# Windowed attention beside a Fourier branch: position minus maximum is turned, the scores are multiplied a second time onto it, and every table of a turn's task slots is rewritten

## The chip, the cores and the metric

The kernel runs on the 8 cores of one Trainium2 chip. Each core handles 4 of the 32 images and nothing passes between the cores. The metric is device microseconds of the slowest core, as a median of runs.

## The reference, cut to what matters

The input is 32 images of 64 x 64 pixels with 32 channels. A group norm and a 3x3 convolution of signs come first (with a residual), then a second group norm whose output is split in two halves of 16 channels. One half goes through a Fourier transform, a change of amplitude and phase, and back. The other half is window attention, which is what the change touches:

```python
qkv = jnp.einsum('bnc,dc->bnd', xw, w_qkv) + b_qkv        # windows of 8x8 = 64 tokens
q, k, v = heads(q), heads(k), heads(v)                    # 4 heads of 4 channels
q = q * hc ** (-0.5)
sim = jnp.einsum('bhic,bhjc->bhij', q, k) + pos_emb
attn = jax.nn.softmax(sim, axis=-1)
out = jnp.einsum('bhij,bhjc->bhic', attn, v)
```

## The kernel before, in words

The attention of an image is cut into CH = 16 units. A unit has R = 4 pieces of 128 x 128 scores, together one PSUM bank of 128 x 512 (128 rows are two heads by 64 query tokens, 128 columns are two heads by 64 keys). Queries and keys are split in bf16 parts and laid out by blocks, so that a product of bf16 operands with 96 rows (`qk_op`) gives exact enough scores.

An image's other work (transposes, convolution, statistics, the Fourier transforms, the output) is cut into tasks. The function `turn(prev, cur, nxt, nx2)` exists once per engine. It walks the 16 units u of the current image. At each u it does that engine's part of the attention, and at named slots it runs tasks of four images: the output of the previous one, the spectrum of the current one, the forward transform of the next, the input and convolution of the one after. `run(side, u, i, task)` places a task: `first`, `side` and `last` say where in a step it stands, u which step. `at(a, b, c)` picks a for image 0, b for images 1 and 2, c for image 3 and the tail. Every engine executes strictly in this written order, and semaphores are the only other order. "Turn 0" to "turn 3" below are the four passes over 16 units. "Step" is one u.

The attention of a unit before the change:

- PE, at step u: `scores(u+1)` writes the bank `s_ps[(u+1) % 2]`: four f32 transposes lay the position bias (L655, which read `cs["pos"]`) and four bf16 products add the scores (L658). Then `turn_probs(u-2)`: four f32 transposes of the probabilities (L666) into the only bank `t_ps`. Then `weigh(u-3)`: eight small products with the values (L677) from `probT`.
- DVE (VectorE), at step u: `find_max(u)` reduces the bank to a maximum per row and head (L1292), and `less_max(u)` writes bank minus maximum into the SBUF ring `prob`, four deep (L1301). The bank is free for PE after it.
- ACT (ScalarE), at step u: `exps(u)` in place on `prob` (L898), then `take_turned(u-2)` copies `t_ps` to `probT` (L904).
- POOL (GpSimd) has no part in the attention of a unit. It does the third bf16 part of queries and keys (L1028, L1033), the phase (L1085 to L1095), the spectrum (L1102 on), squares and amplitudes (L1057 on), in a fixed order per turn.

SP issues almost all transfers. Queries and keys pass through memory (`qk_rows`) on the way to `qk_op`, which has two buffers, one per image parity.

## Time and profile before

| what | value |
|---|---|
| median of 3 runs | 249.35 us (248.89 to 249.99) |
| profiled execution, its time | 249.97 us |
| its span on the slowest core (core 6) | 248.2 us |
| spans of the eight cores | 244.3 to 248.2 us |
| mean granted TensorE clock | 0.95 to 0.99 |

The first row is what a change is measured against. The profiled execution is one run, and its span is the part from the first to the last instruction, so 1.8 us of its time lie outside. PE is the busiest engine, and DVE is close behind; the work of the 64 units starts at about 44 us, after a ramp, and ends at about 230 us, before a tail.

### The profile page before, as it was taken

Reading aid. Unit: us, or ns where it says so; the run is one execution under the profiler, and the core shown is the slowest. Engines: PE = TensorE matmul, PEld = TensorE weight load, DVE = VectorE, ACT = ScalarE, POOL = GpSimd, SP = SyncE. Lnnn points to the kernel's source line nnn. Section 1 sums busy time; section 2 is a strip of 40 time slices with the busy share of each in tenths; the row PEclk is TensorE's granted clock in tenths of the full one; section 3 lists DMA queues with packets and bytes.
Section 4 is the critical chain, followed back from the end, with each engine's and each line's share of the span. In section 5 each row is a group of like instructions: output and inputs, shape, how many; then the busy total and the mean of one; then the engine's idle time right before and its main releaser. Section 6 shows DMA issues by size and latency. Waiting matters only on the chain.

```text
span 248.2 us, 5721 instructions; the slowest of 8 cores (244.3 to 248.2 us)
## 1 busy us (share of the span) xinstructions
PE 214.6 (86%) x2187; PEld 161.3 (65%) x2187; DVE 192.9 (78%) x367; ACT 159.1 (64%) x287; POOL 102.3 (41%) x164
## 2 busy tenths in 40 slices
PE   5678795975997999999997999889998878999891
PEld 1433473664665888777775778678777756877671
DVE  1054697797578889999958699999788989867962
ACT  2246841678766759985734799846769895956500
POOL 0000054788618343595280256691863280420000
PEclk9999999799899799999997999999999999999997
DMA  4990279976899320301799131205994000003003
GB/s 91 258 289 0 66 188 202 235 119 193 232 216 200 63 36 0 95 36 44 227 219 229 52 42 46 85 4 191 228 218 131 3 0 1 3 0 88 3 0 85
DMA packets 24763, 27.39 MB, mean 110 GB/s; under 512 B 14048, under 2 KB 19552, under 8 KB 24736
## 3 DMA queue, kind: packets, MB, share of 16 engines
q1 hardware_dynamic: 24128, 26.57, 44.3%
q10 hardware_dynamic: 608, 0.46, 0.7%
q8 instruction: 17, 0.28, 0.5%
q14 instruction: 10, 0.08, 0.1%
HBM read 17.85 MB, written 9.18 MB: 109 GB/s over the span
## 4 chain that ended last, share of the span: by engine, by line
PE 48%; DVE 20%; ACT 12%; issue 9%; POOL 1%; DVEq 0%; ACTq 0%; POOLq 0%
PE t_ps L666 8%; PE s_ps L655 7%; PE o_ps L677 5%; DVE smax L1292 4%; PE a_ps L633 4%; PE a_ps L594 3%; PE s_ps L658 3%; PE a_ps L555 3%; DVE prob L1301 3%; ACT probT L904 3%; PE a_ps L699 2%; PE a_ps L581 2%; ACT L898 1%; PE a_ps L690 1%; ACT v_op L914 1%
## 5 line engine op out<-in xcount | busy, mean ns | idle before, releaser
L898 ACT ACTIVATE prob<-prob 128x512 f32<-128x512 f32 x64 | 40.4, 631 | 29.8 <-DVE prob L1301 29.5
L1292 DVE TENSOR_REDUCE smax<-s_ps 128x8 f32<-128x512 f32 x64 | 43.4, 678 | 9.0 <-PE s_ps L658 8.9
L666 PE MATMUL t_ps<-c_ident,prob 128*128 128x128 f32 x256 | 40.7, 283 | 9.5 <-ACT probT L904 9.3
L1301 DVE TENSOR_TENSOR prob<-s_ps,smax 128x512 f32<-128x512 f32 x64 | 44.3, 692 | 2.2
L904 ACT ACTIVATE probT<-t_ps 128x512 f32<-128x512 f32 x64 | 37.7, 590 | 12.4 <-PE t_ps L666 12.0
L655 PE MATMUL s_ps<-c_ident,c_middle 128*128 128x128 f32 x256 | 41.2, 284 | 2.1 <-DMA qk_op<-qk_rows 1.8
L655 PEld LDWEIGHTS s_ps<-c_ident,c_middle 128*128 128x128 f32 x256 | 28.4, 145 | 11.7 <-issue 7.4
L666 PEld LDWEIGHTS t_ps<-c_ident,prob 128*128 128x128 f32 x256 | 27.9, 145 | 12.3 <-issue 6.2
L677 PE MATMUL o_ps<-probT,v_op 128*32 128x128 f32 x512 | 27.5, 287 | 0.3 <-ACT probT L904 0.3
L658 PE MATMUL s_ps<-qk_op 96*128 96x128 bf16 x256 | 25.3, 221 | 0.0
L658 PEld LDWEIGHTS s_ps<-qk_op 96*128 96x128 bf16 x256 | 20.0, 98 | 0.7
L1021 POOL TENSOR_TENSOR rstd<-var_eps,minus_half 128x1 f32<-128x1 f32 x4 | 2.2, 554 | 38.7 <-DVE var_eps L1197 33.8
L677 PEld LDWEIGHTS o_ps<-probT,v_op 128*32 128x32 f32 x512 | 10.4, 109 | 11.1 <-issue 9.2
L711 PE MATMUL s_ps<-ones 128*128 128x512 bf16 x49 | 15.3, 454 | 1.0 <-POOL ones L1149 1.0
L898 ACT ACT_TABLE_LOAD x12 | 15.4, 1283 | 0.2
L1102 POOL TENSOR_TENSOR gre<-amp,sc 128x272 f32<-128x272 f32 x4 | 3.0, 761 | 28.2 <-ACT sc L886 28.2
L1324 DVE RECIPROCAL att_r<-sums_of 128x128 f32<-128x128 f32 x16 | 14.0, 914 | 0.1
L1235 DVE TENSOR_SCALAR qk_blocks<-qk_parts,c_first 128x1024 bf16<-128x1024 bf16 (+2 forms) x30 | 13.7, 509 | 0.0
L1164 DVE TENSOR_REDUCE neg_mean<-m_ps 128x1 f32<-128x2 f32 x4 | 0.6, 156 | 15.0 <-PE m_ps L519 15.0
L555 PE MATMUL a_ps<-xn,c_first 128*32 128x256 f32 x128 | 9.3, 439 | 3.2 <-DVE xn L1208 3.2
L633 PE MATMUL a_ps<-c_last,gop 64*128 64x128 f32 x128 | 11.1, 323 | 0.4 <-DVE out_sb L1285 0.4
L633 PEld LDWEIGHTS a_ps<-c_last,gop 64*128 64x128 f32 x128 | 9.4, 222 | 2.2 <-issue 2.2
(152 smaller groups left out, 421.4 us busy)
## 6 DMA issues: line engine op xcount, KB each, us to landing
qk_op<-qk_rows SPq DMA_DIRECT2D x24, 256.0 KB, 9.1
qk_rows<-qk_blocks SPq DMA_DIRECT2D x9, 512.0 KB, 3.2
qk_op<-qk_rows SPq DMA_DIRECT2D x6, 512.0 KB, 7.8
out<-out_sb SPq DMA_DIRECT2D x8, 256.0 KB, 7.6
xin<-x SPq DMA_DIRECT2D x6, 256.0 KB, 8.2
qk_op<-qk_rows SPq DMA_DIRECT2D x8, 192.0 KB, 5.5
qk_rows<-qk_blocks SPq DMA_DIRECT2D x3, 384.0 KB, 6.4
c_last<-in_last SPq DMA_DIRECT2D x1, 977.0 KB, 12.3
```

The costliest lines, as they stand in the source:

```text
L555: last = mm(o[32 * r:32 * r + 32], w[:, g, :], xn[:, r * 2 * T:(r + 1) * 2 * T, :, :].rearrange("p a s w -> p (a s w)"), start=True, stop= ...
L633: last = mm(A[n][:, q * P:(q + 1) * P], gop[rows, q, 1 - part:3 - part, :], inv[rows, part, :], start=part == 0, stop=part == 1)
L655: mm(o[:, r * P:(r + 1) * P], pos_turned, cs["ident"][:, :], is_transpose=True, start=r == 0, stop=False, skip_group_check=True)
L658: last = mm(o[:, r * P:(r + 1) * P], qs, ks, start=False, stop=r == R - 1, skip_group_check=True)
L666: last = nc.tensor.transpose(t_ps[:, r * P:(r + 1) * P], prob[:, u % RING, r * P:(r + 1) * P], cs["ident"][:, :])
L677: last = mm(o_ps[u // GRP % 2][32 * r:32 * r + 32, (u % GRP) * P:(u % GRP + 1) * P], v_op[:, r, u, :], probT[:, u % 2, r * P:(r + 1) * P], ...
L711: mm(s_ps[bank][:, :], ones[:, :], ones[:, :].unsqueeze(1).to_broadcast([P, 4, P]), start=True, stop=True)
L898: a(prob[:, u % RING, :], prob[:, u % RING, :], ACT.Exp).then_inc(sm["prob_ready"], 1)
L904: a(probT[:, u % 2, :], t_ps[:, :], ACT.Copy).then_inc(sm["probT_ready"], 1)
L1292: st.did(v_.tensor_reduce(smax[:, u % 2, :], seg, AX.X, ALU.max))
L1301: v_.tensor_tensor(prob[:, u % RING, :].rearrange("p (a j) -> p a j", j=TOK), seg, smax[:, b, :].unsqueeze(2).to_broadcast([P, 2 * R, TOK] ...
L1324: st.did(v_.reciprocal(att_r[:, cols], sums_of[:, cols]))
```

## The change

Softmax needs exp(score + position - maximum), turned so that keys are on the rows for the product with the values. Before, the finished difference was made on DVE from the PSUM bank, exp was taken, and the probabilities were turned. Now the maximum is still taken from scores plus position, but the difference that is formed is only position minus maximum (no PSUM operand). That is turned on PE into `t_ps`, PE adds the scores a second time with queries and keys exchanged, so that they come out turned, and exp is taken while `t_ps` is read into `probT`. The position for the first pass is now laid into the bank by ACT instead of by PE, except for the first two units. Odd units' differences are made by POOL, even ones by DVE.

```diff
             def scores(i, u):
-                free(pe, "diff_ready", CH * i + u - 1)
                 o = s_ps[u % 2]
-                for r in range(R):
-                    mm(o[:, r * P:(r + 1) * P], pos_turned, cs["ident"][:, :], is_transpose=True, start=r == 0, ...)
+                if laid(i, u):
+                    pe.wait_ge(sm["pos_laid"], CH * i + u - 1)
+                else:
+                    for r in range(R):
+                        mm(o[:, r * P:(r + 1) * P], pos_turned, cs["ident"][:, :], is_transpose=True, start=r == 0, ...)
-            def turn_probs(i, u):
-                pe.wait_ge(sm["prob_ready"], CH * i + u + 1)
+            def turned_scores(i, u):
+                pe.wait_ge(diff_ready[u % 2], (CH * i + u) // 2 + 1)
                 take_bank(("t", 0), "probT_ready", CH * i + u + 1)
                 for r in range(R):
-                    last = nc.tensor.transpose(t_ps[:, r * P:(r + 1) * P], prob[:, u % RING, r * P:(r + 1) * P], cs["ident"][:, :])
+                    mm(t_ps[:, r * P:(r + 1) * P], diff[:, u % RING, r * P:(r + 1) * P], cs["ident"][:, :], is_transpose=True, ...)
+                for r in range(R):
+                    qs, ks = (qk_op[i % 2][:, r, o_, u].rearrange("p h i -> p (h i)") for o_ in range(2))
+                    last = mm(t_ps[:, r * P:(r + 1) * P], ks, qs, start=False, stop=r == R - 1, ...)
# PE's turn: turned_scores(u - 2) now stands ahead of scores(u + 1)
# ACT
+            def lay_pos(i, u):
+                free(act, "max_ready", CH * i + u - 1)
+                a(s_ps[u % 2][:, :]..., cs["pos_rows"][:, :]..., ACT.Copy).then_inc(sm["pos_laid"], 1)
             def exps(i, u):
-                act.wait_ge(sm["diff_ready"], CH * i + u + 1)
-                a(prob[:, u % RING, :], prob[:, u % RING, :], ACT.Exp).then_inc(sm["prob_ready"], 1)
-            def take_turned(i, u):
                 act.wait_ge(sm["tr_done"], CH * i + u + 1)
                 free(act, "pv_done", CH * i + u - 1)
-                a(probT[:, u % 2, :], t_ps[:, :], ACT.Copy).then_inc(sm["probT_ready"], 1)
+                a(probT[:, u % 2, :], t_ps[:, :], ACT.Exp).then_inc(sm["probT_ready"], 1)
# DVE for even units, the same tensor_tensor on POOL for odd ones
             def less_max(i, u):
+                dve.wait_ge(sm["max_ready"], CH * i + u + 1)
                 free(dve, "tr_done", CH * i + u - RING + 1)
-                v_.tensor_tensor(prob[:, u % RING, :]..., seg, smax[:, b, :]..., ALU.subtract).then_inc(sm["diff_ready"], 1)
+                v_.tensor_tensor(diff[:, u % RING, :]..., cs["pos_rows"][:, :]..., smax[:, u % RING, :]..., ALU.subtract).then_inc(diff_ready[0], 1)
# SP: the rows of image i wait for the last use of qk_op by image i - 2
-                    sp.wait_ge(sm["s_done"], CH * (i - 1))
+                    sp.wait_ge(sm["tr_done"], CH * (i - 1))
# one line of each engine's table; almost every line changes like this
-                run(side, 0, prev, lambda: inverse_ky(prev))
+                run(last, at(1, 0, 0), prev, lambda: inverse_ky(prev))
-                run(last, 0, prev, lambda: invert_sums(prev, 0, 0))
+                run(side, 1, prev, lambda: invert_sums(prev, 0, 0))
```

POOL's turn was a plain list and is now a table of slots like the others, with its long tasks cut in two (`second_part` and `third_part`, `phase` and `whole_turns`, `spectrum` and `spread_spectrum`, `amplitudes` and `shift_amplitudes`) and `less_max` of the odd units between them. The constant pack `middle` grows by `pos_rows` (64 KB). The memory set aside for descriptors is made smaller, to make room in SBUF.

What stands in the rows of PE in turn 1, in steps with few tasks. In the change a digit behind `s_ps`, `o_ps` or `qk_op` is the buffer. Before:

```order
L655 MATMUL s_ps0<-c_ident,c_middle 128x128 x4
L658 MATMUL s_ps0<-qk_op1 128x128 x4
L666 MATMUL t_ps<-c_ident,prob 128x128 x4
L677 MATMUL o_ps0<-probT,v_op 32x128 x4
L655 MATMUL s_ps1<-c_ident,c_middle 128x128 x4
L658 MATMUL s_ps1<-qk_op1 128x128 x4
```

And of the change, at the same place:

```order
L674 MATMUL t_ps<-c_ident,diff 128x128 x4
L677 MATMUL t_ps<-qk_op1 128x128 x4
L666 MATMUL s_ps1<-qk_op1 128x128 x4
L688 MATMUL o_ps0<-probT,v_op 32x128 x4
L674 MATMUL t_ps<-c_ident,diff 128x128 x4
L677 MATMUL t_ps<-qk_op1 128x128 x4
```

Four transposes left each step and four bf16 products came; the work on `t_ps` now stands ahead of the first-pass scores.

ACT at the start of turn 1 before (`qkf`: take_qk, `x2`: take_x2, `atn`: angle):

```order
L829 ACTIVATE qkf<-a_ps,qk_bias,c_first 128x2x16x16 x2
L839 ACTIVATE qk_parts<-qkf 128x1024
L898 ACTIVATE prob<-prob 128x512
L904 ACTIVATE probT<-t_ps 128x512
L893 ACTIVATE x2<-a_ps 128x256 x2
L881 ACT_TABLE_LOAD
L881 ACTIVATE atn<-rec 128x272
L898 ACT_TABLE_LOAD
L898 ACTIVATE prob<-prob 128x512
L904 ACTIVATE probT<-t_ps 128x512
```

And of the change:

```order
L840 ACTIVATE qkf<-a_ps,qk_bias,c_first 128x2x16x16 x2
L916 ACTIVATE probT<-t_ps 128x512
L892 ACT_TABLE_LOAD
L892 ACTIVATE atn<-rec 128x272
L850 ACTIVATE qk_parts<-qkf 128x1024
L909 ACTIVATE s_ps0<-c_middle 128x512
L916 ACT_TABLE_LOAD
L916 ACTIVATE probT<-t_ps 128x512
L904 ACTIVATE x2<-a_ps 128x256 x2
```

The laying of the position (L909) stands in ACT's queue behind such tasks, and PE's scores wait for it.

POOL in turn 1, the change alone (before, there was no `diff` row on POOL at all, and the phase and the rest followed one another directly):

```order
L1034 TENSOR_TENSOR diff<-c_middle,smax 128x512
L1112 TENSOR_TENSOR pha<-atn,sig2 128x272
L1113 TENSOR_TENSOR pha<-pha,around 128x272
L1115 TENSOR_TENSOR pha<-pha,c_last 128x272
L1116 TENSOR_TENSOR pha<-pha,c_last 128x272
L1121 TENSOR_SCALAR arg<-pha 128x272
L1122 TENSOR_SCALAR arg<-pha 128x272
L1025 TENSOR_SCALAR sq<-arg 128x544
L1025 TENSOR_SCALAR sq<-sq 128x544
L1126 TENSOR_TENSOR arg<-arg,sq 128x544
L1034 TENSOR_TENSOR diff<-c_middle,smax 128x512 x2
L1133 TENSOR_TENSOR gre<-amp,sc 128x272
```

Between the difference of unit 5 (first row) and that of unit 7 lie nine instructions of the phase.

## Rows read from the trace of the kernel before

**Rows 1.** The page's first part: busy time, share of the span, instructions.

```profile
PE 214.6 (86%) x2187; PEld 161.3 (65%) x2187; DVE 192.9 (78%) x367; ACT 159.1 (64%) x287; POOL 102.3 (41%) x164
```

**Rows 2.** The chain that ended last, by engine and by line.

```profile
PE 48%; DVE 20%; ACT 12%; issue 9%; POOL 1%; DVEq 0%; ACTq 0%; POOLq 0%
by line: issue 9.1%; PE t_ps L666 7.6%; PE s_ps L655 6.9%; PE o_ps L677 4.9%; DVE smax L1292 4.5%; PE a_ps L633 3.9%; PE a_ps L594 3.3%; PE s_ps L658 3.0%; PE a_ps L555 3.0%; DVE prob L1301 2.8%; ACT probT L904 2.8%; PE a_ps L699 2.5%; PE a
```

**Rows 3.** Windows of turns 0 to 3: busy us of each engine.

```profile
44.00:93.00 49.00, 42.27 (x411) 32.10 (x404) 38.63 (x70) 35.27 (x60) 29.64 (x46) 0.90 0.73 162
93.00:146.00 53.00, 50.49 (x551) 39.69 (x554) 46.44 (x89) 37.40 (x70) 25.98 (x40) 0.97 0.42 107
146.00:190.00 44.00, 41.56 (x483) 33.46 (x475) 40.09 (x75) 33.80 (x63) 25.28 (x39) 1.00 0.52 131
190.00:230.00 40.00, 36.08 (x428) 28.68 (x427) 34.17 (x58) 29.91 (x54) 13.07 (x24) 1.00 0.06 15
```

The columns are the window, its length, then busy us of PE, PE's weight loads, DVE, ACT and POOL, the granted clock, the DMA share and GB/s.

**Rows 4.** Timeline of turn 3, one step without tasks: start, us, engine and instruction.

```profile
219.40 0.66 PE L655 MATMUL s_ps<-c_ident,c_middle 128*128 128x128 f32 x4
219.89 0.39 PE L658 MATMUL s_ps<-qk_op 96*128 96x128 bf16 x4
220.12 0.61 PE L666 MATMUL t_ps<-c_ident,prob 128*128 128x128 f32 x4
220.66 0.43 PE L677 MATMUL o_ps<-probT,v_op 128*32 128x128 f32 x8
221.01 0.66 PE L655 MATMUL s_ps<-c_ident,c_middle 128*128 128x128 f32 x4
```

**Rows 5.** Groups by line with shapes kept apart: busy us, mean ns, idle before.

```profile
L1301 DVE TENSOR_TENSOR prob<-s_ps,smax 128x512 f32<-128x512 f32 x64 | 44.3, 692 | 2.2
L898 ACT ACTIVATE prob<-prob 128x512 f32<-128x512 f32 x64 | 40.4, 631 | 29.8 <-DVE prob L1301 29.5
```

**Rows 6.** The same view for POOL; below, its timeline from phase's first instruction to last.

```profile
L1095 POOL TENSOR_TENSOR arg<-arg,sq 128x544 f32<-128x544 f32 x4 | 5.4, 1350 | 0.3
L1057 POOL TENSOR_TENSOR sq<-ri 128x544 f32<-128x544 f32 x4 | 4.5, 1119 | 0.3 <-DVE ri L1251 0.3
...
106.05 0.77 POOL L1085 TENSOR_TENSOR pha<-atn,sig 128x272 f32<-128x272 f32 x1
...
111.76 1.34 POOL L1095 TENSOR_TENSOR arg<-arg,sq 128x544 f32<-128x544 f32 x1
```

**Rows 7.** The chain around 230 us: one round trip of the bank t_ps.

```profile
230.14 0.60 PE t_ps L666 x4
230.74 0.02 issue
230.76 0.61 ACT probT L904
231.37 0.14 issue
```

**Rows 8.** Timeline of DVE at the start of turn 2: smax of units 0 and 1.

```profile
145.73 0.68 DVE L1292 TENSOR_REDUCE smax<-s_ps 128x8 f32<-128x512 f32 x1
149.91 1.71 DVE L1324 RECIPROCAL att_r<-sums_of 128x128 f32<-128x128 f32 x2
151.53 0.63 DVE L1292 TENSOR_REDUCE smax<-s_ps 128x8 f32<-128x512 f32 x1
```

**Rows 9.** Timeline of DVE beside POOL, and L1334 with its min/median/max ns.

```profile
203.75 1.52 DVE L1316 TENSOR_SCALAR sums_of<-att_u,c_middle 128x256 f32<-128x256 f32 x1
203.78 1.34 POOL L1095 TENSOR_TENSOR arg<-arg,sq 128x544 f32<-128x544 f32 x1
L1334 DVE TENSOR_TENSOR att<-att_u,sums_of x16: 411/426/1561, 100.2 to 240.5; 128x256 f32<-128x256 f32 x16
```

**Rows 10.** DMA issues: KB each and median us to landing.

```profile
c_middle<-in_middle SPq DMA_DIRECT2D x1, 708.5 KB, 9.8
```

**Rows 11.** The groups by line again: ACT's table loads for exp.

```profile
L898 ACT ACT_TABLE_LOAD x12 | 15.4, 1283 | 0.2
```

More of the change, by code:

```diff
@@ L757, in turn @@
+                run(at(last, side, side), at(0, 3, 3), nxt, lambda: transpose_z(nxt))
+                run(at(last, side, side), at(4, 5, 0), nx2, lambda: transpose_in(nx2))
+                run(at(side, first, side), at(5, 6, 4), nxt, lambda: dft_rows(nxt))
+                run(at(last, side, first), at(5, 6, 5), nx2, lambda: mean(nx2))
                 if cur is None:
-                    run(side, 3, prev, lambda: output_rest(prev, 0))
+                    run(at(first, side, first), at(3, 2, 3), prev, lambda: output_rest(prev, 0))
@@ L767, in turn @@
[L767 to L774 removed]
+                    run(at(side, last, last), at(5, 3, 4), prev, lambda: warm(10))
@@ L778, in turn @@
                         step()
+                    for i, v in behind(u - TURN_LAG, prev, cur):
+                        turned_scores(i, v)
                     for i, v in ahead(u + 1, cur, nxt):
                         scores(i, v)
-                    for i, v in behind(u - TURN_LAG, prev, cur):
-                        turn_probs(i, v)
                     for step in side.get(u, []):
@@ L959, in turn @@
-                run(first, 6, nxt, lambda: take_u(nxt))
-                run(first, 6, nx2, lambda: sign(nx2))
-                run(first, 8, cur, lambda: sines(cur))
-                run(first, 9, nxt, lambda: take_cosines(nxt))
-                run(side, at(11, 14, 14), nxt, lambda: amplitude(nxt))
+                run(at(side, first, first), 0, nxt, lambda: take_qk(nxt + 1))
+                run(last, 0, nxt, lambda: first_part(nxt + 1))
+                run(at(last, side, side), at(4, 1, 1), prev, lambda: take_x2(prev))
@@ new lines, in turn @@
+                run(at(last, first, first), at(0, 3, 6), cur, lambda: take_values(cur, 1))
+                run(side, at(3, 0, 0), cur, lambda: angle(cur))
+                run(first, at(2, 4, 4), nxt, lambda: take_z(nxt))
+                run(at(first, side, side), at(5, 5, 0), nx2, lambda: take_image(nx2))
+                run(first, at(6, 6, 5), nxt, lambda: take_u(nxt))
+                run(first, at(6, 7, 6), nx2, lambda: sign(nx2))
+                run(at(first, first, side), 8, cur, lambda: sines(cur))
@@ L964, in turn @@
+                run(at(side, first, first), at(9, 9, 11), nxt, lambda: take_cosines(nxt))
+                run(at(side, last, last), at(11, 12, 12), nxt, lambda: amplitude(nxt))
                 run(side, 15, nxt, lambda: take_values(nxt, 0))
                 for u in range(CH):
+                    for i, v in ahead(u + 1, cur, nxt):
+                        if laid(i, v):
+                            lay_pos(i, v)
                     for step in first.get(u, []):
                         step()
-                    if u % GRP == GRP - 1:
-                        for i, v in behind(u - TURN_LAG - 2, prev, cur):
+                    for i, v in behind(u - TURN_LAG - 2, prev, cur):
+                        if v % GRP == GRP - 1:
@@ L970, in turn @@
                             even_heads(i, v // GRP)
-                    for i, v in behind(u, prev, cur):
+                    for i, v in behind(u - TURN_LAG, prev, cur):
                         exps(i, v)
@@ L974, in turn @@
                         step()
-                    for i, v in behind(u - TURN_LAG, prev, cur):
-                        take_turned(i, v)
                     for step in last.get(u, []):
@@ L1394, in turn @@
-                run(last, at(12, 14, 14), nx2, lambda: normalise(nx2))
-                run(last, at(13, 14, 15), cur, lambda: take_p(cur, 1))
+                run(last, at(2, 1, 0), nxt, lambda: blocks(nxt + 1, 0))
+                run(at(first, side, side), at(4, 6, 6), nxt, lambda: blocks(nxt + 1, 1))
+                run(at(side, first, first), at(5, 7, 9), nxt, lambda: blocks(nxt + 1, 2))
+                run(at(last, first, last), at(5, 6, 4), nx2, lambda: negative_mean(nx2))
+                run(at(side, first, last), at(6, 7, 5), nx2, lambda: edges(nx2))
@@ new lines, in turn @@
+                run(at(first, first, side), at(7, 8, 9), prev, lambda: finish(prev, 0))
+                run(at(last, first, first), at(8, 8, 12), prev, lambda: finish(prev, 1))
+                run(at(last, first, first), at(6, 8, 7), nx2, lambda: residual(nx2, 0))
+                run(last, at(8, 10, 10), nx2, lambda: residual(nx2, 1))
+                run(last, at(8, 10, 10), nx2, lambda: gather_stats(nx2))
+                run(at(first, last, side), at(11, 9, 11), nxt, lambda: take_spectrum(nxt))
@@ new lines, in turn @@
+                run(at(last, first, first), at(10, 11, 11), nx2, lambda: deviation(nx2))
+                run(at(first, side, first), at(14, 13, 14), nxt, lambda: half_turns(nxt))
+                run(at(first, last, side), 13, nx2, lambda: variance(nx2))
+                run(at(last, last, side), at(11, 14, 14), cur, lambda: take_p(cur, 0))
+                run(at(last, side, side), at(14, 14, 13), nx2, lambda: normalise(nx2))
+                run(at(first, side, last), 15, cur, lambda: take_p(cur, 1))
```

176 lines of the change are left out of this document (88 added, 88 removed).

## The prediction, made before the changed kernel ran

> **What bounds the kernel now.** I read the busy shares first. PE is busy 86% of the span and DVE 78%, ACT 64%, POOL only 41% [rows 1]. Two engines are near the limit, so I asked the chain of waits which of them time passes through. It gives PE 48% and DVE 20% of the span, ACT 12%, and 9% "issue", most of which stands between instructions of PE and DVE [rows 2]. The windows say that this holds in every turn: in turn 1 PE is busy 50.5 of 53 us and DVE 46.4; in turn 2 it is 41.6 and 40.1 of 44; in turn 3 36.1 and 34.2 of 40 [rows 3]. Turn 0 is looser (42.3 and 38.6 of 49). POOL has 25 to 30 us of work in turns 0 to 2.
>
> The timeline of a step without tasks shows how PE's time is made up: from the position's transposes to the scores 0.49 us, from there to the next transposes 0.23, to the weighing 0.54, and to the next step 0.35, together 1.61 us, start to start [rows 4]. Nothing else is full in such a step: DVE needs 0.68 + 0.69 us for maximum and difference, ACT 0.63 + 0.61 for exp and copy [rows 5, 7, 8].
>
> **The change part by part.**
>
> PE. Of 64 position layings 62 go, at 0.49 us each: 30.4 us. In come 64 second passes of scores. They have the shape of the first ones, so 0.23 us each between other work [rows 4]: 14.7 us. PE's own need falls by 15.7 us. How much of it is on the path? The laying has 6.9% of 248.2 us on the chain, which is 17.1 us, and that is 56% of the 30.4 us [rows 2]. I take the same 56% of the net: 8.8 us. The bounds are 0, if something else takes the place everywhere, and 15.7.
>
> DVE. 32 of 64 differences leave it, at 0.69 us: 22.1 us. The difference has 2.8% of the span on the chain, or 6.9 of 44.3 us, 16% [rows 2, 5]. At 16% the gain is 3.5 us; the bounds are 0 and 22.1, the second impossible as long as PE needs as much as it does, so 0 to about 7.
>
> POOL. It gets 32 two-input instructions of 512 elements. The nearest rows are those of 544 elements, 1.12 and 1.35 us [rows 6]; 32 x 1.2 is 38 us, so POOL comes to 141 us, 57% of the span, and in turn 1 to 26 + 8 x 1.2 = 36 of some 50 us. That fits by busy time. It has two units' time (TURN_LAG) before PE asks for a difference. In turn 1 the longest run of tasks between two of them is the nine instructions of phase and whole turns, 106.05 to 113.10, 7.05 us [rows 6]. POOL can start on unit 5 in step 5, and PE wants unit 7 in step 9, four steps later; a step of turns 0 to 2 lasts 49, 53 or 44 us over 16, about 3 us [rows 3]. So the cover is 12 us for 1.2 + 7.05 + 1.2. In turn 3 a step is 2.5 us, the cover is thinner, and the tasks are cut up more. I cost POOL's lateness at 0, with a rival below for the other case.
>
> DVE against POOL. The remaining difference on DVE used to have one operand in PSUM and now has both in SBUF. The trace shows what can happen to such an instruction: the division L1334, with both inputs in SBUF, takes 0.43 us in the median and up to 1.56. A DVE instruction of the same 256 elements took 1.52 us when it began 0.03 us before POOL's of 1.34 us, and ended 0.15 us after it [rows 9]. So each of the 32 differences costs 0.69 us if it meets nothing and at most 0.69 + 1.34 if it meets a whole instruction of POOL. POOL will be busy 57% of the time with instructions of mostly 0.4 to 1.3 us; half of one is about 0.5 us, times 0.57 is 0.3. I take 0.3 us, 10 us of DVE's time in all, of which 20% (DVE's share of the chain) is on the path: -1.9 us.
>
> By the Trainium skill, "SBUF — State Buffer", section "Who interferes with whom", a VectorE instruction with two SBUF inputs contends with a GpSimd instruction that reads SBUF, and whichever issued first holds the port for its whole duration while the other is fully blocked. The stretched rows agree with it. Taken at its hardest, every remaining difference waiting out a full POOL instruction, it would add 43 us to DVE and take 22 away, and that would make the change a loss; it is the second rival.
>
> ACT. Per unit it has now a copy into PSUM and an exp out of PSUM, in place of an exp in SBUF and a copy. The rows nearest to the two are 0.63 and 0.61 us, whichever way they are matched [rows 5, 7], so busy time changes by 0. The 12 table loads for exp stay, each after a load for another function, since every turn still has three other functions between exps [rows 11].
>
> The round trip of `t_ps`. There is one such bank. Before: transposes 0.60, 0.02, the copy 0.61, and 0.14 until PE starts again [rows 7], 1.37 us, hidden under PE's 1.61. Now the second pass lies inside it: 0.49 to the scores and 0.39 for them is 0.88 in place of 0.60, so 0.88 + 0.02 + 0.61 + 0.14 = 1.65 us. PE's own need in a bare step would be 1.61 - 0.49 + 0.23 = 1.35. So a step without tasks of PE goes from 1.61 to 1.65: it gains nothing. By the slots in the new tables, 27 of the 64 steps have no task on PE (3 in turn 1, 11 in turn 3): 27 x 0.04 is -1.1 us. The other 37 give PE work to do during the round trip and can gain the full 0.26 us, 9.6 us in all. That agrees with the 8.8 us above, found in another way.
>
> Placement. At the start of each of turns 1 to 3 DVE has a pile of tasks in step 0: from smax of unit 0 to that of unit 1 pass 5.80 us, two reciprocals of 1.71 us among them [rows 8], where a step has 186 / 64 = 2.9 us on average [rows 3]. The change puts those reciprocals into step 1 and the division into step 2. The work itself stays, so at best the excess of 2.9 us a turn is saved, 8.7 us, and at worst none. I take half of 1.71 us, three times: 2.6 us. Other moves I cost at 0 on balance: they are to slots near the old ones, and I can tell no sign.
>
> At the head the pack `middle` grows from 708.5 KB by 64 KB, 0.9 us at the 9.8 us of the whole [rows 10]. That is the upper bound; I take 0, since only the second half of the ramp reads this pack. The new wait of SP, for the last use of `qk_op`, falls two steps into a turn, before the blocks of the next image exist: 0. If it were late, the whole of a next turn's scores would be late.
>
> Sum: 8.8 + 3.5 - 1.9 - 1.1 + 2.6 = 11.9 us. The profiled execution took 249.97 us, so 238.1 on its scale. That run is 0.6 above the median, which gives 237.5; I say 238.
>
> **The rivals.**
>
> *More than that.* PE is the limit nearly everywhere, and 15.7 us come off in full with 3.5 of DVE and some of the turn starts: 249.35 - 15.7 - 3.5 - 2.6 = about 228. For it speaks PE's 95% in turn 1. Against it speak the bare steps, whose round trip keeps them at 1.65.
>
> *DVE and POOL block each other, and odd units come late.* Place: any stretch in which POOL is busy without a gap, above all the phase and the spectrum. Price: the break-even of DVE's time is 22.1 / 32 = 0.69 us of blocking for each of its differences. At 1.34 each DVE has 192.9 - 22 + 43 = 214 us, as much as PE has now, with PE waiting on it, since `turned_scores` now stands ahead of the next first-pass scores and one late difference stops both. With the 43 - 22 = 21 us more of DVE passing at about 30% (its 20% of the chain grows as it becomes the limit), plus the 0 gained on PE, the time is about 256. It decides from about 0.7 us per difference on.
>
> *No change: ACT takes the gain.* The laying stands in ACT's queue behind its tasks, and scores no longer run ahead of ACT. ACT has 12 table loads of 1.28 us for exp [rows 11] and 12 before them for the other functions. If each such pair (2.6 us) stalls PE by 1 us more than today, 12 us go, and the time is 249. For it: ACT's waits for the difference are 29.5 us today, slack that PE and DVE run ahead in [rows 5]. Against it: two banks of scores give a whole step of cover, about 3 us.
>
> **How the numbers follow.** A measurement of this kernel tells about 0.5%, 1.25 us, from no change. My forecast, 231 to 245, has 0.52. More than that (below 231) 0.13. ACT taking most or all of the gain (245 to 251) 0.17, of which about 0.07 still lies below 248.1 and 0.07 within the bound. Blocking or lateness (over 250.6) 0.19 with the edge of the former. So faster 0.72, same 0.08, slower 0.20. The range 228 to 252 leaves out about 0.04 below and 0.14 above; the forecast's own is 231 to 245.
>
> **What would show it.** In the new profile PE's busy time should be near 199 us, DVE's 175 to 185, POOL's near 141, ACT's unchanged. The new difference on DVE should have a median near 0.69 us and a mean near 1.0; a mean over 1.4 would be the second rival. Bare steps of turn 3 should be 1.65 us apart, start to start, with PE waiting for probT. The laying of the position should rarely release PE: over 10 us of waiting there is the third rival. The first step of turns 1 to 3 should be under 5 us. The forecast is wrong if PE waits for POOL's difference for more than a few us, or if the granted clock falls below the 0.90 to 1.00 of the turns [rows 3] because PE now waits in each step.

## The result

| | before | changed |
|---|---|---|
| median of 20 runs each | 250.61 us (248.89 to 252.50) | 252.0 us (250.43 to 254.84) |
| profiled execution: slowest core's span | 248.2 us | 250.4 us |
| spans of the eight cores | 244.3 to 248.2 us | 246.2 to 250.4 us |

The ratio is 1.0052, 95% interval 1.0030 to 1.0074: the changed kernel is about 1.3 us slower, where 238 us were forecast, with 231 to 245 as the range. With more runs than the three shown ahead of the prediction the kernel before has its median at 250.61. All times below are turned into us with that figure: a ratio of 1.01 is 2.5 us. Some executions of any of these kernels fall into a slower state of the chip, so every ratio is of the others alone, and nothing is read from the trace of the first experiment, which fell into it (992.58 us).

The page of the changed kernel, its busy times and its chain by engine, which answer to [rows 1] and the first line of [rows 2]:

```profile
PE 208.0 (83%) x2195; PEld 156.1 (62%) x2195; DVE 188.7 (75%) x335; ACT 156.4 (62%) x285; POOL 143.2 (57%) x196
...
PE 28%; POOL 20%; DVE 19%; issue 15%; ACT 6%; ACTq 1%; DMA 1%; POOLq 0%; DVEq 0%
```

PE lost 6.6 us of busy time, not 15.7, and DVE 4.2, not the 12 of my sum. The chain has given up 20 of PE's 48%, and POOL went from 1% to 20%: a change that took work from the two busy engines gave a fifth of the path to the third.

The windows of turns 0 to 3 (columns as in [rows 3]), cut at the first `smax` of each turn:

```profile
44.50:92.40 47.90, 41.20 (x426) 31.05 (x430) 35.89 (x64) 35.84 (x62) 38.68 (x52) 0.86 0.69 160
92.40:145.10 52.70, 47.77 (x526) 37.76 (x522) 47.66 (x81) 37.23 (x69) 37.30 (x49) 0.90 0.46 112
145.10:193.10 48.00, 40.94 (x504) 33.01 (x496) 41.46 (x67) 34.77 (x64) 36.36 (x49) 0.96 0.48 121
193.10:232.50 39.40, 34.14 (x432) 27.17 (x428) 30.38 (x51) 27.20 (x51) 21.87 (x31) 0.96 0.07 15
```

Cut in the same way, the turns of before take 49.0, 53.0, 44.3 and 38.3 us. So turns 0 and 1 gained 1.1 and 0.3, turn 2 lost 3.7 and turn 3 lost 1.1; the head is 0.8 longer and the tail 2.0 shorter. The granted clock fell in every turn: 0.90, 0.97, 1.00 and 1.00 before, now 0.86, 0.90, 0.96 and 0.96. DVE in turn 1 is as busy as before (47.7 against 46.4), with 8 differences fewer. Turn 2 is no chance of one core: on all eight it takes 48.0 to 49.5 us, and 44.2 to 45.1 before.

The groups by line that the prediction spoke of (busy us, mean ns, idle before); they answer to [rows 5]:

```profile
L909 ACT ACTIVATE s_ps<-c_middle 128x512 f32<-128x512 f32 x62 | 37.1, 599 | 14.0 <-DVE smax L1335 13.9
L1034 POOL TENSOR_TENSOR diff<-c_middle,smax 128x512 f32<-128x512 f32 x32 | 34.6, 1084 | 30.0 <-DVE smax L1335 29.8
L1341 DVE TENSOR_TENSOR diff<-c_middle,smax 128x512 f32<-128x512 f32 x32 | 29.7, 930 | 1.1
L1276 DVE TENSOR_SCALAR qk_blocks<-qk_parts,c_first 128x1024 bf16<-128x1024 bf16 x18 | 18.1, 1051 | 0.0
```

The difference is near what I had taken, 0.93 us in the mean. But `qk_blocks`, of which I had not spoken, took 18.1 us; before it was this:

```profile
L1235 DVE TENSOR_SCALAR qk_blocks<-qk_parts,c_first 128x1024 bf16<-128x1024 bf16 x18 | 10.0, 604 | 0.0
```

A stretch at the start of turn 1, DVE and then POOL (start, us, engine, instruction):

```profile
98.09 1.75 DVE L1365 RECIPROCAL att_r<-sums_of 128x128 f32<-128x128 f32 x2
99.76 3.07 DVE L1276 TENSOR_SCALAR qk_blocks<-qk_parts,c_first 128x1024 bf16<-128x1024 bf16 x2
...
103.46 2.19 DVE L1341 TENSOR_TENSOR diff<-c_middle,smax 128x512 f32<-128x512 f32 x1
...
98.25 1.04 POOL L1034 TENSOR_TENSOR diff<-c_middle,smax 128x512 f32<-128x512 f32 x1 [0.96 <-DVE smax L1335]
99.25 2.12 POOL L1049 TENSOR_TENSOR qkf<-qkf,qk_parts 128x1024 f32<-128x1024 f32 x1
101.46 1.10 POOL L1022 TENSOR_SCALAR qk_parts<-qkf 128x1024 bf16<-128x1024 f32 x1
102.98 2.12 POOL L1058 TENSOR_TENSOR qk_parts<-qkf,qk_parts 128x1024 bf16<-128x1024 f32 x1 [0.43 <-DVE qk_blocks L1276]
```

The two blocks, 0.87 us for the pair in the trace of before, where they stood between POOL's instructions, took 3.07 beside POOL's of 2.12 and 1.10. The difference took 2.19 beside the next of 2.12.

What PE waited for (us in total, times, longest). "PEld" is its weight loads, which run ahead of the matmuls:

```profile
PE t_ps L674 <- POOL diff L1034: 7.4, 5, 2.4
PE s_ps L666 <- ACT s_ps L909: 5.7, 7, 1.4
PEld s_ps L666 <- ACT s_ps L909: 7.5, 9, 1.6
PEld t_ps L674 <- POOL diff L1034: 9.3, 7, 2.7
```

The two rows of a wait show the same stops but for a few short ones, once by the matmul and once by its weight load (the longest for POOL ended at 211.16 us in both, 2.40 and 2.67 us long), so they must not be added. The expectations below add them where they speak of 16.7 and 13.2 us. What PE's matmuls stood for POOL's difference is 7.4 us, for the laying 5.7.

### The profile page after: what moved, and what is told of

Read it like the earlier page. It is cut to its first block, busy times and chain, and to the rows that moved or that the text cites. A ratio compares the mean times of both kernels' runs of the same rounds, so it can differ in the third digit from the quotient of the medians.

```text
span 250.4 us, 5765 instructions; the slowest of 8 cores (246.2 to 250.4 us)
## 1 busy us (share of the span) xinstructions
PE 208.0 (83%) x2195; PEld 156.1 (62%) x2195; DVE 188.7 (75%) x335; ACT 156.4 (62%) x285; POOL 143.2 (57%) x196
## 4 chain that ended last, share of the span: by engine, by line
PE 28%; POOL 20%; DVE 19%; issue 15%; ACT 6%; ACTq 1%; DMA 1%; POOLq 0%; DVEq 0%
PE t_ps L674 6%; POOL diff L1034 5%; DVE smax L1335 4%; PE t_ps L677 2%; DVE rec L1308 2%; PE a_ps L561 2%; PE a_ps L639 2%; PE o_ps L688 2%; ACT probT L916 2%; DVE xn L1249 2%; PE s_ps L666 2%; POOL sq L1025 2%; PE a_ps L710 2%; PE s_ps L722 2%; DVE qk_blocks L1276 2%
## 5 line engine op out<-in xcount | busy, mean ns | idle before, releaser
L674 PE MATMUL t_ps<-c_ident,diff 128*128 128x128 f32 x256 | 44.6, 302 | 13.5 <-POOL diff L1034 7.4
L1034 POOL TENSOR_TENSOR diff<-c_middle,smax 128x512 f32<-128x512 f32 x32 | 34.6, 1084 | 30.0 <-DVE smax L1335 29.8
L674 PEld LDWEIGHTS t_ps<-c_ident,diff 128*128 128x128 f32 x256 | 30.6, 154 | 25.0 <-issue 14.5
L909 ACT ACTIVATE s_ps<-c_middle 128x512 f32<-128x512 f32 x62 | 37.1, 599 | 14.0 <-DVE smax L1335 13.9
L1341 DVE TENSOR_TENSOR diff<-c_middle,smax 128x512 f32<-128x512 f32 x32 | 29.7, 930 | 1.1
L677 PE MATMUL t_ps<-qk_op 96*128 96x128 bf16 x256 | 26.9, 231 | 0.0
L677 PEld LDWEIGHTS t_ps<-qk_op 96*128 96x128 bf16 x256 | 21.5, 104 | 1.1
L1276 DVE TENSOR_SCALAR qk_blocks<-qk_parts,c_first 128x1024 bf16<-128x1024 bf16 (+2 forms) x30 | 21.8, 777 | 0.0
L840 ACT ACTIVATE qkf<-a_ps,qk_bias,c_first 128x512 f32<-128x512 f32 (+2 forms) x10 | 6.6, 688 | 5.0 <-PE a_ps L561 5.0
L639 PE MATMUL a_ps<-c_last,gop 64*128 64x128 f32 x128 | 9.0, 283 | 0.5 <-POOL g L1028 0.5
## 6 DMA issues: line engine op xcount, KB each, us to landing
xin<-x SPq DMA_DIRECT2D x6, 256.0 KB, 10.6
```

What stands on the lines that cost most here:

```text
L674: mm(t_ps[:, r * P:(r + 1) * P], diff[:, u % RING, r * P:(r + 1) * P], cs["ident"][:, :], is_transpose=True, start=r == 0, stop=False, ski ...
L677: last = mm(t_ps[:, r * P:(r + 1) * P], ks, qs, start=False, stop=r == R - 1, skip_group_check=True)
L909: a(s_ps[u % 2][:, :].rearrange("p (r x) -> p r x", r=R), cs["pos_rows"][:, :].unsqueeze(1).to_broadcast([P, R, P]), ACT.Copy).then_inc(sm ...
L1034: tt(diff[:, u % RING, :].rearrange("p (r h j) -> p r h j", r=R, h=2), cs["pos_rows"][:, :].rearrange("p (h j) -> p h j", h=2).unsqueeze(1 ...
L1276: v_.tensor_scalar(qk_blocks[:, part, first:end, b, :], qk_parts[:, part % 2, columns(n)].rearrange("p (u i) -> p u i", i=TOK), cs["blocks ...
L1341: v_.tensor_tensor(diff[:, u % RING, :].rearrange("p (r h j) -> p r h j", r=R, h=2), cs["pos_rows"][:, :].rearrange("p (h j) -> p h j", h= ...
```

## The experiments

Each ratio is to the kernel before. I went in with three theories: A, DVE and POOL hold each other up and POOL's differences come late; B, the coupling of PE, ACT and DVE has lost its slack; C, PE's second pass and the longer round trip of `t_ps`.

**All differences on DVE**, POOL has none:

```diff
-                        if v % 2 == 0:
-                            less_max(i, v)
+                        less_max(i, v)
```

> The changed kernel with all 64 differences on VectorE and none on GpSimd, nothing else changed. Theory A (VectorE and GpSimd hold each other up and GpSimd's odd differences come late: in the changed kernel the difference on VectorE took 0.93 us in place of 0.69, the block products 21.8 us in place of 13.7, and PE waited 16.7 us for GpSimd's difference): VectorE gets 32 x 0.69 = 22 us of work back but loses some 10 us of stretching, PE no longer waits for a difference for more than 3 us, and the time is that of before or less, 245 to 250. Theory B (the chain between ACT, PE and VectorE is too tight: the position is laid by ACT, and the turned scores stand ahead of the first ones): the waits stay, VectorE is fuller, and the time rises by 2 to 6 us, to 254 or more. Theory C (the round trip of t_ps): no change from the changed kernel, 252, plus what VectorE's work costs.

1.0105 (1.0071 to 1.0139). POOL's share is worth 1.3 us of gain over doing it all on DVE. It isn't what turned the forecast round.

**PE lays the position again**, everything else as in the change:

```diff
-            return (i, u) not in ((0, 0), (0, 1))
+            return False
```

> The changed kernel with the position laid by PE for every unit, as before; ACT lays nothing. PE gets 62 x 0.49 = 30 us of work back, ACT loses 37 us. Theory B (ACT's queue delays the laying, and with it the scores): ACT's laying released PE for 13.2 us and ACT itself waited 13.9 us for the maximum; without it the time should fall or stay, 248 to 253, in spite of 30 us more on PE. Theories A and C: PE is fuller than ever (238 us of work), and the time rises by 8 us or more, to 260.

1.0252 (1.0183 to 1.0321), 5.0 us slower than the change, with PE busy 227.3 us. ACT has 30 us less to do in it (126.4), so the 5.0 are what is left after anything that this gave.

**Scores ahead of `turned_scores` in PE's step**, as before the change:

> The changed kernel with PE's first-pass scores of unit u+1 ahead of the turned scores of unit u-2 again, as before the change. Theory B: a late difference or a late exp no longer stops the next scores, VectorE gets its bank earlier, and 2 to 5 us come back, 247 to 250. Theory A: the late differences stay late; at most 1 us comes back, 251 to 252. Theory C: the scores' 0.23 us now fill the wait for exp as the weighing did; within 1 us of 252.

1.1047 (1.1001 to 1.1093). PE waited 28.3 us for the laying (L909), its weight loads 39.0 in the same stops. With the laying on ACT the new order is needed: the laying of unit u+1 waits for the maximum of unit u-1, and in this kernel PE asks for it first thing in its step.

**The second pass left out** (its output isn't the reference's):

```diff
-                for r in range(R):
-                    qs, ks = (...)
-                    last = mm(t_ps[:, r * P:(r + 1) * P], ks, qs, start=False, ...)
```

> The changed kernel without the second pass of scores onto t_ps: exp is taken of position minus maximum alone. What is left out: the four bf16 products on t_ps of each unit. PE loses 64 x 0.23 = 15 us of work and the round trip of t_ps falls from 1.65 to 1.37 us. Theory C (the round trip is what eats the gain): bare steps fall from 1.63 to under 1.4 us and the time by 8 us or more, to 244 or less. Theories A and B (PE is no longer the limit; it waits for others): the time falls by 4 us or less, 248 to 252.

1.0031 (0.9994 to 1.0067). PE's busy time fell by 8 us to 200.1 and the time by 0.5. Bare steps did fall, to 1.41 and 1.44 us, start to start, and the time did not follow. Theory C falls.

**One more step for the difference**, `TURN_LAG` 3 in place of 2:

> The changed kernel with one more step between the maximum of a unit and its work on t_ps (3 instead of 2); every table as in the change. Theory A (late differences of POOL and DVE stop PE: 16.7 us of waiting for POOL's at the start of turned_scores): with a step of about 3 us more cover most of it goes, 3 to 6 us of time come back, 246 to 249. Theory B (the loss is the order of the tasks and the coupling ACT, PE, DVE within the same unit, not the age of the difference): under 1 us of change, 251 to 253.

1.065 (1.0595 to 1.0704), 15 us slower, though PE no longer stood for POOL's difference (7.4 us before `t_ps` in the change; its weight loads 5.2 in place of 9.3). PE's waits for the laying grew from 5.7 to 10.7 us and those for `probT` from 6.1 to 12.4. Each later part of a unit moves by a step against the task tables too, and I did not take that apart; what it shows is that POOL's lateness can shrink while the time grows.

**The new softmax with the old tables**, differences all on DVE; and **the old softmax with the new tables**. With the first experiment and the kernel before they make a square.

> The new softmax with all differences on DVE, and with the old tables of PE, ACT and DVE and POOL's old plain list. Its partner is the kernel with the same softmax and the new tables (1.0105 of the kernel before). If the new tables bring the 2.6 us or more that I gave the placement, this one is 2 to 5 us slower than its partner, about 256 to 259. If the new tables cost, it is faster than its partner, under 252. If placement is neutral, about 253.5.

> The old softmax with the new tables of all four engines. If the loss of the change lies in the new tables alone, 252 to 255. If the tables give what I forecast (2.6 us), 247 to 248.5, and the softmax is what costs. Neutral tables: 249.5 to 251.5.

| ratio to before | old tables | new tables |
|---|---|---|
| old softmax | 1 | 1.0414 (1.0354 to 1.0473) |
| new softmax, all on DVE | 1.0246 (1.0200 to 1.0291) | 1.0105 (1.0071 to 1.0139) |

Two things follow. The tables belong to their softmax: they cost the old one 10.4 us and give the new one 3.5. And the softmax alone costs 6.2 us, where the forecast had it gain: this is the part in which it failed. Of the first kernel, the page, its difference and PE's wait for the laying:

```profile
PE 208.7 (82%) x2195; PEld 157.2 (62%) x2195; DVE 199.4 (78%) x367; ACT 156.5 (61%) x285; POOL 115.6 (45%) x164
...
L1342 DVE TENSOR_TENSOR diff<-c_middle,smax 128x512 f32<-128x512 f32 x64 | 54.9, 858 | 2.2
...
PE s_ps L666 <- ACT s_ps L909: 11.6, 9, 4.7
PEld s_ps L666 <- ACT s_ps L909: 5.6, 8, 1.5
```

The difference with both operands in SBUF costs DVE 10.6 us more than the one from PSUM did [rows 5], beside POOL's old work alone; DVE's sum grew by 6.5. And the laying stops PE for 11.6 us (the second row shows mostly stops of the first again).

**Unused differences on POOL**: the kernel with the old softmax and the new tables, and 32 more instructions on POOL that nobody waits for:

```diff
+                    for i, v in behind(u, prev, cur):
+                        if v % 2 == 1:
+                            tt(spare[:, :]..., cs["pos"][:, :]..., spare_max[:, :]..., ALU.subtract)
```

Each waits for the scores of its unit, so POOL's own tasks behind it come later too.

> The kernel of the run before (old softmax, new tables) with 32 more instructions on POOL: differences of 128x512 into a spare tile that nothing reads, at the places where the change has its odd units'. Nobody waits for the result, so what it costs over its partner is contention with DVE plus POOL's own tasks coming later. If contention is the cost (up to 1 us of DVE per instruction, 20% to 30% of it on the path), 3 to 8 us over the partner; if not, under 1 us.

1.0597 (1.0543 to 1.0650), 4.6 us over its partner at 1.0414. Pages and two DVE lines of the partner and then of this kernel:

```profile
PE 220.1 (85%) x2187; PEld 165.2 (64%) x2187; DVE 196.8 (76%) x367; ACT 158.8 (61%) x287; POOL 102.9 (40%) x164
...
L1252 DVE TENSOR_SCALAR qk_blocks<-qk_parts,c_first 128x1024 bf16<-128x1024 bf16 x18 | 16.4, 957 | 0.0
```

```profile
PE 220.9 (84%) x2187; PEld 164.7 (63%) x2187; DVE 203.2 (77%) x367; ACT 158.3 (60%) x287; POOL 136.7 (52%) x197
...
L1332 DVE TENSOR_TENSOR prob<-s_ps,smax 128x512 f32<-128x512 f32 x64 | 44.3, 692 | 2.2
L1266 DVE TENSOR_SCALAR qk_blocks<-qk_parts,c_first 128x1024 bf16<-128x1024 bf16 x18 | 18.7, 1090 | 0.0
```

Work on POOL whose result nobody reads costs DVE 6.4 us of busy time, and the kernel 4.6 (2.6 to 6.6). That POOL's own tasks came later is not the cause as far as the traces show: the waits of the other engines for POOL are those of the partner (ACT 4.9 and 1.1 us, DVE 1.4, in both), but for 0.2 us. The difference that reads PSUM stays at 0.69 us. The blocks stand at 16.4 us by the new tables alone, so most of their 8.1 us of growth is where the tables put them, beside POOL's long instructions, as the stretch above shows for one pair; with the old tables and the new softmax they took 9.1.

**The two reliefs in the kernel before**: PE's laying left out for all units but the first two, odd units' differences on DVE cut to 8 elements a row (with exp taken of the negative there, so that numbers stay small), and both.

```diff
-                    mm(o[:, r * P:(r + 1) * P], pos_turned, cs["ident"][:, :], is_transpose=True, start=r == 0, ...)
```
```diff
-                v_.tensor_tensor(prob..., seg, smax..., ALU.subtract)
+                n = 1 if u % 2 == 1 and (i > 0 or u >= RING) else TOK
+                v_.tensor_tensor(prob...[:, :, 0:n], seg[:, :, 0:n], smax..., ALU.subtract)
```

> The kernel before, with PE's laying of the position left out for all units but the first two (scores then come without position; its output is not the reference's). It asks how much of PE's 30 us passes to the time where nothing else is changed. If 56% passes, as my step on PE took from the chain, the time falls by 17 us to about 234. If DVE and its chain with ACT are what holds the steps together, so that PE only fills its gaps, it falls by under 8 us, 243 or more.

> The kernel before, with the odd units' differences on DVE cut from 512 to 8 elements a row (output not the reference's): some 17 us of DVE's work go and no work is added anywhere. If 16% to 20% passes, as I took, the time falls by 3 to 4 us, 247. If DVE is the true limit beside PE, it falls by 8 to 15 us, 236 to 243.

> The kernel before with both: PE's laying left out and the odd units' differences on DVE cut to 8 elements a row (output not the reference's). PE's laying alone gave nothing (1.002), DVE's short differences alone 2.6 us (0.990). If the engines limit each other in turn, so that PE's relief counts only once DVE is relieved, the two together give clearly more than 2.6 us, 6 to 12 us, 240 to 245. If PE's work is beside the path altogether, or the lower clock takes it back, together they give 2 to 4 us, 247 to 249.

| kernel before, without | ratio | PE busy | DVE busy |
|---|---|---|---|
| nothing | 1 | 214.6 | 192.9 |
| PE's laying | 1.0023 (0.9993 to 1.0053) | 199.6 | 192.9 |
| odd differences, but for 8 elements | 0.9897 (0.9834 to 0.9960) | 215.9 | 179.3 |
| both | 0.9873 (0.9822 to 0.9925) | 198.2 | 178.7 |

PE's laying taken away gives nothing, alone or with DVE relieved (0.6 us, within the noise). Windows by turn of the kernel without the laying, and what PE waits for:

```profile
43.20:92.00 48.80, 38.95 (x349) 27.14 (x349) 38.69 (x71) 35.51 (x60) 29.91 (x46) 0.83 0.71 163
92.00:147.00 55.00, 48.78 (x510) 35.92 (x508) 46.74 (x90) 37.33 (x70) 26.37 (x40) 0.88 0.40 103
147.00:190.40 43.40, 35.54 (x399) 26.41 (x391) 40.09 (x75) 33.94 (x63) 24.95 (x38) 0.96 0.53 133
190.40:229.40 39.00, 31.16 (x342) 22.58 (x341) 32.43 (x55) 27.84 (x50) 13.08 (x24) 0.91 0.06 14
...
PE t_ps L668 <- ACT probT L906: 19.1, 20, 2.0
PE s_ps L660 <- DMA qk_op<-qk_rows: 4.0, 2, 3.0
```

62 layings at 0.49 us are 30.4 us, yet PE's busy time fell by 15.0 only: the granted clock is 0.83 to 0.96 in place of 0.90 to 1.00, and the matmuls left in a unit's attention are longer (305 ns in place of 283 for the turning of the probabilities). Of the other 15 us, 9.8 turned into waiting for `probT` (9.3 us before, 19.1 now).

The steps tell what held the time. From maximum to maximum of the 64 units there are 63 of them, and 43 have the length of before within 0.05 us. Twelve are shorter, by 4.7 us together, among them two bare ones of turn 3 (1.34 and 1.33 in place of 1.61 and 1.62). Eight are longer, by 6.5 us, and three of these make 5.1 of it: they went from 3.23 to 5.07, from 4.79 to 6.47 and from 4.36 to 5.93 us, at granted clocks of 0.65, 0.77 and 0.82 where it had been 1.00. The maxima at both ends of the last of the three, before and then without the laying (start, us, engine, instruction):

```profile
214.35 0.68 DVE L1292 TENSOR_REDUCE smax<-s_ps 128x8 f32<-128x512 f32 x1
218.71 0.69 DVE L1292 TENSOR_REDUCE smax<-s_ps 128x8 f32<-128x512 f32 x1 [2.36 <-PE s_ps L658]
...
214.75 0.68 DVE L1294 TENSOR_REDUCE smax<-s_ps 128x8 f32<-128x512 f32 x1
220.68 0.69 DVE L1294 TENSOR_REDUCE smax<-s_ps 128x8 f32<-128x512 f32 x1 [2.13 <-PE s_ps L660]
```

And a window of 4 us in that stretch without the laying, PE busy throughout at a granted clock of 0.52:

```profile
213.00:217.00 4.00, 4.00 (x28) 3.10 (x28) 3.09 (x6) 3.96 (x6) 2.57 (x5) 0.52 0.00 0
```

So most steps were not PE's to shorten, and the lower clock took back what the others gave.

**POOL's differences short**, the changed kernel with only 8 elements a row:

```diff
-                tt(diff..., cs["pos_rows"]..., smax..., ALU.subtract)
+                tt(diff...[:, :, :, 0:n], cs["pos_rows"]...[:, 0:n]..., smax..., ALU.subtract)    # n = 1
```

> The changed kernel with POOL's differences cut from 512 to 8 elements a row, after the first two (output not the reference's); their place in POOL's queue and every wait stay. If the instruction's 1.04 us and what it blocks on DVE are the cost, the time falls by 5 to 9 us, 243 to 247. If the cost is where the odd units' maxima stand in DVE's order, or POOL's other tasks beside DVE's, under 2 us.

0.9762 (0.9716 to 0.9807), 7.3 us faster than the change and 6.0 faster than before.

```profile
PE 204.1 (84%) x2195; PEld 152.6 (63%) x2195; DVE 184.5 (76%) x335; ACT 155.9 (64%) x285; POOL 117.8 (49%) x196
...
PE t_ps L674 <- POOL diff L1035: 2.0, 1, 2.0
```

DVE has 4.2 us less to do with the same instructions, and of PE's five waits for POOL's difference one is left. Against the kernel with all differences on DVE (1.0105) it is 8.6 us faster (7.2 to 10.0): that is what the 32 differences are worth once they leave DVE and cost POOL little.

**Five late differences on DVE**: those for which PE stopped in the trace of the change.

```diff
+            return u % 2 == 0 or (i, u) in ((0, 1), (1, 11), (2, 9), (2, 11), (3, 5))
```

> The changed kernel with the five differences for which PE stopped in the trace of the change (unit 1 of image 0, 11 of image 1, 9 and 11 of image 2, 5 of image 3; 7.4 us of waiting) given to DVE, all else the same. If a few late differences of POOL are the cost, 3 to 6 us come back, 246 to 249. If late differences are only where a general lack of slack shows, the waits move to other units and the time stays within 1 us of 252.

0.9976 (0.9933 to 1.0019): 1.9 us faster than the change. None of PE's 7.4 us of standing for POOL's difference is left, and a quarter of that arrived in the time, with DVE busy 4.6 us more (193.3). It is the fastest full computation of the study beside the kernel before, and can't be told from it.

**Keeping DVE and POOL apart**: the phase on POOL moved from step 5 to step 3 and DVE's first blocks behind the difference of unit 2, in turns 1 and 2; then DVE's blocks alone spread over the steps, without and with the five differences.

```diff
-                run(at(last, side, last), at(5, 5, 2), cur, lambda: phase(cur))
+                run(at(last, first, last), at(5, 3, 2), cur, lambda: phase(cur))
```
```diff
-                run(last, at(2, 1, 0), nxt, lambda: blocks(nxt + 1, 0))
+                run(at(last, side, last), at(2, 2, 0), nxt, lambda: blocks(nxt + 1, 0))
-                run(at(side, first, first), at(5, 7, 9), nxt, lambda: blocks(nxt + 1, 2))
+                run(at(side, side, first), at(5, 7, 9), nxt, lambda: blocks(nxt + 1, 2))
```

> The changed kernel with two moves in turns 1 and 2 only: POOL's phase goes from step 5 ahead of the difference of unit 3, and DVE's first blocks of queries and keys go behind the difference of unit 2, so that fewer of DVE's SBUF instructions run beside POOL's two-input ones. If DVE instructions stretched by POOL (qk_blocks 1.05 us in place of 0.60, the difference up to 2.20) are where the gain went, DVE's busy time falls by 4 to 8 us and the time by 2 to 5 us, 247 to 250. If the stretching lies beside the path, no change; if the later difference of unit 3 stops PE, 1 to 2 us slower.

> The changed kernel with the same spreading of DVE's blocks alone; POOL's tasks and all differences as in the change. Steps that are evened out: 249 to 251. Stretching that only moves: 251.5 to 252.5.

> The kernel with the five late differences on DVE, and in turns 1 and 2 DVE's three pairs of query and key blocks spread over the steps (the first behind the difference of unit 2, the third behind the maximum of unit 7). If the two long steps of turns 1 and 2, over 5 us each in which DVE does blocks beside POOL, hold up the laying and PE, 2 to 4 us less than its partner without the move (0.998 of the kernel before): 246 to 249. If the stretching only moves to the instructions that now stand beside POOL, as with the phase moved (DVE's busy time unchanged at 189 there), within 1 us of its partner.

1.0099 (1.0062 to 1.0136), 1.0076 (1.0034 to 1.0119) and 1.0035 (1.0006 to 1.0064): nothing gained over the change (1.0052) or over the five on DVE (0.9976). The first of the three, its page and two DVE lines:

```profile
PE 208.6 (83%) x2195; PEld 156.6 (63%) x2195; DVE 189.2 (76%) x335; ACT 156.4 (62%) x285; POOL 144.3 (58%) x196
...
L1276 DVE TENSOR_SCALAR qk_blocks<-qk_parts,c_first 128x1024 bf16<-128x1024 bf16 x18 | 13.4, 792 | 0.0
L1375 DVE TENSOR_TENSOR att<-att_u,sums_of 128x256 f32<-128x256 f32 x16 | 11.6, 766 | 0.3
```

The blocks shrank by 4.7 us, the division grew by 3.2 from 8.4, and DVE's sum stayed. In these three placements, with POOL busy 56% to 58% of the time, moving a task only chose who was held up.

## Why the prediction was wrong, step by step

The square and the change split the result into three parts that add up. The reordered softmax, with the old tables and DVE alone: 6.2 us lost. The new tables on it: 3.5 gained. Half of the differences on POOL: 1.3 gained. Together 1.4 lost. My sum had, in the same parts, 8.8 - 1.1 = 7.7 gained, 2.6 gained, and 3.5 - 1.9 = 1.6 gained. Two parts were right within a microsecond, each with a noise of 1 us and more, and one was wrong by 13.9: 7.7 us of gain that did not come, and 6.2 of loss for which the sum had no term.

- **PE, "I take the same 56% of the net: 8.8 us": this is the step that failed.** The share of the laying on the chain of waits says which instructions the path ran over. It doesn't say that the path gets shorter without them. Measured, 0 of 30.4 us pass in the kernel before, and 0.5 us of the second pass in the changed one. In the kernel before 43 of 63 steps kept their length without the laying, and a lower clock took back what the others gave. It isn't that PE's time never counts: with PE busy 227 us (PE lays again) it cost 5.0 us.
- **The laying on ACT, for which the sum had no term: why it costs is shown in part.** In PE's place stand waits for `probT`, for the laying, and for `qk_op`. My third rival named ACT's laying and set its mark at 10 us of waiting. PE stood for it 5.7 us in the change, under the mark, and 11.6 with the old tables, over it, where the release of a score bank had cost PE 0.3 us before. So the rival was half true: with 249 it is nearer than my 238, but its sign shows only where the tables are the old ones. By the code, a score bank that went PE, DVE, PE now goes PE, DVE, ACT, PE, in ACT's queue; that the additional hop is the whole of the 6.2 us is argued and not shown. A part of it may be DVE's stretched difference: 10.6 us, of which 6.5 arrive in DVE's sum, and at the 19% below that makes 1.2 to 2.0 us, an estimate.
- **DVE, "16% to 20% on the path": right in the kernel before.** 13.6 us less of busy time gave 2.6 us, 19% (interval 7% to 31%). In the changed kernel DVE counts for more: 22.1 us of differences off DVE are worth 8.6, 39%. So that the part "half of the differences on POOL" came out near 1.6 is luck. It is 8.6 us gained, where I had 3.5, less 7.3 for POOL, where I had 1.9.
- **"+0.3 us per remaining difference": right in what it counted, too narrow in what it left out.** Measured 0.24. But the rest of DVE's instructions took 10.4 us more, 8.1 of it in `qk_blocks`, and 6.4 of those by the new tables alone. DVE's relief was 4.2 us and not 12. The rows had held a warning: the 1.52 us of [rows 9] are of a TENSOR_SCALAR, which reads one tile in full, `att_u`. I had applied half of the rule I cited. The section "Who interferes with whom" of the Trainium skill's "SBUF — State Buffer" names, beside instructions with two SBUF inputs, those in the faster two-port modes. `qk_blocks` has a single bf16 SBUF input, and its stretching from 0.44 to 1.5 us agrees; the reciprocals of f32 beside POOL (0.88 us each at 98.09, with POOL busy from 98.25 on) were not held up.
- **POOL's lateness, costed at 0: wrong.** I compared the time of POOL's queue with the length of average steps, about 3 us, and the steps of turns 1 and 2 last from 0.99 to 6.04 us. PE stopped five times, 7.4 us, and the sign named for it ("more than a few us") showed. Removing the length of POOL's differences gives 7.3 us back (6.0 to 8.6); giving the five late ones to DVE gives 1.9 net (0.7 to 3.1), and POOL's mere activity costs 4.6 in a kernel in which nobody waits for it. These come from two kernels, so that the larger part is contention is likely and not shown.
- **Round trip of `t_ps`, 1.65 us: right.** Turn 3's bare steps start 1.63 to 1.66 apart; one round trip and the start of the next, of turn 2, in the chain of waits:

```profile
179.75 0.63 PE t_ps L674 x4
180.38 0.24 PE t_ps L677 x4
180.62 0.02 issue
180.64 0.61 ACT probT L916
181.25 0.14 issue
181.38 0.63 PE t_ps L674 x4
```

- **Placement, 2.6 us: near in size (3.5), but not for the reason given.** The first steps of turns 1 to 3 took 5.1, 5.1 and 4.9 us in place of 5.8, and I had said under 5. In turns 1 and 2 the second steps then took 5.3 us in place of 3.1, so there the pile moved one step on. The tail is 2.0 us shorter, which I had not counted. That the sizes agree is luck as far as this shows.
- **ACT's busy time 0: right** in sum (156.4 after 159.1). **PE near 199: wrong**, 208.0, in the main because of the clock (a mean of 0.936 after 0.967; the four transposes onto `t_ps` at 302 ns each after 283); the forecast had named the clock as what could make it wrong.

Open: turn 2 is 3.7 us longer. With POOL's differences short it still takes 46.8 us against 44.3, and evening out DVE's blocks left it at 47.8 to 49.6. Both halves of the change lengthen it (46.6 and 47.3 us apart), and I can't name the instruction.

## What to carry to other kernels

A share of the chain of waits is no price: before costing a relief by it, take the work out and time the kernel, compare its steps one by one, or at least look for the next loop of the same length (here `probT`, for which PE waited 9.3 us already in the trace of before). Work given to GpSimd (POOL) can be paid twice, as busy time there and as longer DVE instructions beside it (here 6.4 us of DVE's time for 32 instructions that nobody waited for), and in this kernel a better placement only chose which instruction was held up. A table of slots tuned to one dataflow can cost another (here 10.4 us), so the two are judged together.

## What the runs showed of the hardware

TensorE's clock took back part of what its relief gave. In turn 0 of the change PE waited 2.04 us for POOL; the next four matmuls took 1.11 us in place of 0.61, which is the lower of the two levels:

```profile
51.90 0.61 PE L674 MATMUL t_ps<-c_ident,diff 128*128 128x128 f32 x4
...
54.99 1.11 PE L674 MATMUL t_ps<-c_ident,diff 128*128 128x128 f32 x4 [2.04 <-POOL diff L1034]
```

The windows around it, of 4 us, with the granted clock in the column behind POOL's:

```profile
50.00:54.00 4.00, 2.04 (x23) 1.61 (x21) 1.89 (x4) 3.92 (x10) 3.68 (x3) 1.00 0.93 177
54.00:58.00 4.00, 3.01 (x23) 2.37 (x24) 4.00 (x7) 2.62 (x5) 2.94 (x3) 0.60 0.29 37
58.00:62.00 4.00, 3.56 (x26) 2.66 (x25) 3.96 (x6) 3.96 (x7) 2.77 (x3) 0.50 0.81 287
```

The clock stood at 1.00 while PE was half idle and fell behind it, to 0.50 (1.2 GHz) in the third window, where PE was busy 3.56 of 4 us. In the kernel before, without its laying, PE's busy time is 15 us over what the removed instructions leave, and the three steps that grew most stand at granted clocks of 0.65 to 0.82.
